# A two-layer graph kernel: the order of SyncE's pass, the group of VectorE's adds and the queue of the zeroing are changed

### Which function is being tuned?

```python
h = relu(layernorm(x));  x = x + layer0(h, node_vec1, src, dst, edge_attr_4, edge_attr_12)
h = relu(layernorm(x));  x = x + layer1(h, src, dst, edge_attr_64, edge_attr_4)

# a layer, in essence
hs   = linear(h)                       # per node
w    = mlp(edge_features)              # layer 0: 12 -> 100 -> 192 with silu; layer 1: 64 -> 224
msg  = products(w, hs[src], edge_attr) # per edge: scalar and vector parts
agg  = segment_sum(msg, dst, N)
out  = linear_skip(h) + linear_out(agg)
```

### What was edited?

In SyncE's pass the four stores of the sums move: in layer 1 they stand between the two edge loads, in layer 0 behind both edge loads and ahead of the load and the store of the split. The zeroing of layer 1's accumulator leaves SyncE's list and is issued by ScalarE, one pass later. VectorE adds the two halves of a tile in group 1 instead of group 0, and what follows on the tile in layer 0 moves back with it: the Newton steps from groups 1 and 2 to groups 2 and 3, the shift and the skip to group 0 of a later pass, ScalarE's norm from group 3 to group 0 of the pass after. The drains at the ends of the layers follow.

```diff
 # SyncE
                             def quad(i):
+                                more_edges = not isinstance(i, int) or (i + 1) * QUAD + 2 < NSUP
                                 if within(i - LAG, 0, NTILE):
                                     windows_stored(i - LAG)
                                     load_sums(i - LAG)
-                                if within(i + 1, 0, NQUAD):
-                                    load_edges(i + 1, 0)
-                                    if not isinstance(i, int) or (i + 1) * QUAD + 2 < NSUP:
-                                        load_edges(i + 1, 1)
+                                load_edges(i + 1, 0)
+                                if n == 0 and more_edges:
+                                    load_edges(i + 1, 1)
+                                if within(i - 1, 0, NQUAD):
+                                    for j in range(QUAD):
+                                        store_sums(i - 1, j)
+                                if n == 1 and more_edges:
+                                    load_edges(i + 1, 1)
                                 if n == 0 and within(i + 3, 0, NQUAD):
                                     load_split(i + 3)
                                 if n == 0 and within(i + 2, 0, NQUAD):
                                     store_split(i + 2)
-                                if within(i - 1, 0, NQUAD):
-                                    for j in range(QUAD):
-                                        store_sums(i - 1, j)
-                                if within(i - LAG, 0, NTILE):
-                                    zero_next(i - LAG)
                                 if within(i - LAG - 1, 0, NTILE):
                                     store_tile(i - LAG - 1)
...
 # ScalarE
+                            def zero_next(t):
+                                act.dma_start(acc[1][:, tile_rows(t), :].rearrange("h p f -> p h f"),
+                                              zero[0:TR, :].unsqueeze(1).broadcast_to([TR, 2, F])).then_inc(sums_zero1, 16)
...
-                                    if n == 0 and j == 3 and within(i - LAG, 0, NTILE):
-                                        node_norm(i - LAG)
+                                    if n == 0 and j == 0 and within(i - LAG - 1, 0, NTILE):
+                                        node_norm(i - LAG - 1)
+                                    if n == 0 and j == 3 and within(i - LAG - 1, 0, NTILE):
+                                        zero_next(i - LAG - 1)
...
 # VectorE
-                                    if within(t, 0, NTILE) and j == 0:
+                                    if n == 0 and j == 0 and within(t - 1, 0, NTILE):
+                                        node_shift(t - 1)
+                                    if now and j == 1:
                                         add_half(t, 0)
-                                    if node and j in (1, 2):
-                                        node_rstd(t, 4 * j - 4)
-                                    if node_before and j == 3:
+                                    if node and j >= 2:
+                                        node_rstd(t, 4 * j - 8)
+                                    select(i + (j + 1) // QUAD, (j + 1) % QUAD)
+                                    if n == 0 and j == 0 and within(t - 2, 0, NTILE):
                                         node_skip(t - 2)
-                                    if node and j == 3:
-                                        node_shift(t)
-                                    select(i + (j + 1) // QUAD, (j + 1) % QUAD)
-                                    if within(t, 0, NTILE) and j == 0:
+                                    if now and j == 1:
                                         add_half(t, 1)
...
                                     multiply(i, j)
-                                    if node and j == 0:
+                                    if node and j == 1:
                                         node_stats(t)
```

More of the change, by code:

```diff
@@ L911, in store_tile @@
                                     sp.dma_start(out[tile_rows(t), :], x1_tile(t)).then_inc(e.tile_out, 16)
[L913 to L916, removed]
                             def edges_first():
@@ L962, in drain @@
                                     store_sums(NQUAD - 1, j)
-                                for t in range(last - 2, last + 1):
-                                    zero_next(t)
                                 windows_stored(last)
@@ L996, in _ @@
                         layers = [layer(L0), layer(L1)]
[L998 to L1001, removed]
                         with sp.If(is_windowed(sp)):
                             layers[0][0]()
-                            zero_rest()
                             layers[0][1]()
@@ L1320, in windowed @@
                                 if n == 0:
+                                    node_norm(t - 3)
                                     node_transposed_out(t - 3)
@@ L1329, in windowed @@
                                 if n == 0:
+                                    for u in range(t - 3, t + 1):
+                                        zero_next(u)
                                     node_norm(t - 1)
@@ L1362, in tile @@
                             def tile(t):
+                                zero_next(t)
                                 node_norm(t)
@@ L1376, in _ @@
                         act.dma_start(X1[:, :].rearrange("p (t f) -> p t f", f=F), xs[0:TAIL0, :].rearrange("(t p) f -> p t f", p=TR)).then_inc(x1_in, 16)
+                        for h in range(2):
+                            rest = (ROWS - TAIL0) // 3
+                            act.dma_start(acc[1][h, TAIL0:ROWS, :].rearrange("(p k) f -> p k f", k=3),
+                                          zero[0:rest, :].unsqueeze(1).broadcast_to([rest, 3, F])).then_inc(sums_zero1, 16)
                         layers = [layer(L0), layer(L1)]
@@ L1488, in quad @@
                                 t = i - LAG
-                                node = n == 0 and within(t, 0, NTILE)
-                                node_before = n == 0 and within(t - 2, 0, NTILE)
+                                now = within(t, 0, NTILE)
+                                node = n == 0 and now
                                 for j in range(QUAD):
@@ L1503, in quad @@
-                                    select(i + (j + 1) // QUAD, (j + 1) % QUAD)
-                                    if within(t, 0, NTILE) and j == 0:
+                                    if now and j == 1:
                                         add_half(t, 1)
-                                    if node and j in (1, 2):
-                                        node_rstd(t, 4 * j - 3)
+                                    if node and j >= 2:
+                                        node_rstd(t, 4 * j - 7)
@@ L1508, in quad @@
                                     multiply(i, j)
-                                    if node and j == 0:
+                                    if node and j == 1:
                                         node_stats(t)
-                                    if node and j in (1, 2):
-                                        node_rstd(t, 4 * j - 2)
+                                    if node and j >= 2:
+                                        node_rstd(t, 4 * j - 6)
                                     if within(g + QUAD, 0, NSUP):
@@ L1514, in quad @@
                                         indices(g + QUAD, j)
-                                    if node and j == 0:
+                                    if node and j == 1:
                                         node_moments(t)
-                                    if node and j in (1, 2):
-                                        node_rstd(t, 4 * j - 1)
+                                    if node and j >= 2:
+                                        node_rstd(t, 4 * j - 5)
                                     scale(g + 1, (j + 1) % QUAD)
@@ L1538, in drain @@
                                 if n == 0:
+                                    node_shift(t - 3)
                                     node_skip(t - 4)
```

### What did one profiled run look like?

How to read it: one execution, slowest core, us unless ns; L and a number is a source line. 1 busy time by engine, 2 the same in 40 slices (tenths; PEclk the granted TensorE clock), 3 DMA queues, 4 the chain that set the end, 5 groups by cost and what they waited for, 6 DMA issues and landing times.

```text
span 3259.1 us, 76054 instructions
## 1 busy us (share of the span) xinstructions
PE 2423.1 (74%) x20252; PEld 1703.8 (52%) x20252; DVE 1508.0 (46%) x5133; ACT 1257.3 (39%) x6585; POOL 1667.0 (51%) x1719
## 2 busy tenths in 40 slices
PE   7867888888887888887786767767676676766766
PEld 5645556565555556565554444444444444444444
DVE  3445555555555555555454434444343443434443
ACT  3334444444444444444343333333333333333333
POOL 3165555555555555555364545445454444544543
PEclk9978888888888888888788887888888888887888
DMA  6453333333333333333232222222222222222222
GB/s 178 130 135 94 91 92 91 91 92 90 91 92 90 92 92 92 92 92 92 64 86 68 68 71 65 69 67 70 69 66 70 67 69 69 66 72 67 69 67 54
DMA packets 268829, 272.26 MB, mean 84 GB/s; under 512 B 88528, under 2 KB 230985, under 8 KB 268655
## 3 DMA queue, kind: packets, MB, share of 16 engines
q0 software_dynamic: 82976, 147.77, 18.3%
q1 hardware_dynamic: 173223, 119.90, 13.3%
q10 hardware_dynamic: 12584, 4.04, 0.6%
HBM read 219.47 MB, written 52.05 MB: 83 GB/s over the span
## 4 chain that ended last, share of the span: by engine, by line
PE 42%; SPq 18%; issue 15%; DMA 13%; DVE 5%; DVEq 1%; ACT 1%; ACTq 0%; POOL 0%; POOLq 0%
PE aps L804 16%; DMA accin<-acc 8%; SPq L876 7%; PE wps L784 7%; PE tps L824 7%; SPq L880 6%; PE wps L782 4%; DMA acc<-sums 4%; DVE Pr L791 3%; PE tps L1109 2%; PE tps L825 2%; PE hps L777 1%; SPq L871 1%; DMA X<-xs 1%; SPq L915 1%
## 5 line engine op out<-in xcount | busy, mean ns | idle before, releaser
L1032 POOL DMA_INDIRECT G<-table,idx x1662 | 1630.1, 981 | 1450.4 <-DVE idx L1414 1018.3
L804 PE MATMUL aps<-Pr,S 128*32 128x160 f32 (+1 forms) x13296 | 869.1, 392 | 671.7 <-DVE Pr L791 642.1
L804 PEld LDWEIGHTS aps<-Pr,S 128*32 128x32 f32 x13296 | 511.9, 126 | 917.3 <-issue 849.5
L1248 ACT ACTIVATE agg_sb<-aps 128x64 f32<-128x64 f32 x554 | 122.1, 220 | 1241.5 <-PE aps L804 1238.1
L793 DVE TENSOR_TENSOR Pr<-wps,G 128x384 f32<-128x384 f32 x554 | 305.4, 551 | 582.6 <-PE wps L784 304.6
L791 DVE TENSOR_TENSOR Pr<-wps,G 128x288 f32<-128x288 f32 x1385 | 549.7, 446 | 0.0
L784 PE MATMUL wps<-tp_sb,query 64*128 64x224 f32 x1662 | 425.8, 393 | 0.0
L1402 DVE TENSOR_TENSOR S<-eq,meta_sb 128x384 f32<-128x384 f32 x554 | 308.9, 558 | 169.0 <-PE aps L804 153.6
L782 PE MATMUL wps<-fc_sb,hid 100*128 100x192 f32 x1662 | 383.6, 375 | 0.0
L784 PEld LDWEIGHTS wps<-tp_sb,query 64*128 64x128 f32 x1662 | 315.7, 204 | 78.6 <-issue 58.2
L782 PEld LDWEIGHTS wps<-fc_sb,hid 100*128 100x128 f32 x1662 | 341.0, 226 | 0.2
(11 more groups left out here) (138 smaller groups left out, 1915.5 us busy)
## 6 DMA issues: line engine op xcount, KB each, us to landing
query<-query_t SPq DMA_DIRECT2D x139, 192.0 KB
G<-table,idx POOLq DMA_INDIRECT x1662
rad<-split_d SPq DMA_DIRECT2D x417, 54.0 KB
accin<-acc SPq DMA_DIRECT2D x138, 113.8 KB
acc<-sums SPq DMA_DIRECT2D x554, 20.0 KB
acc<-zero POOLq DMA_DIRECT2D x20, 400.0 KB, 3.7
acc<-zero SPq DMA_DIRECT2D x69, 113.8 KB
split_d<-rad_p SPq DMA_DIRECT2D x70, 108.0 KB
```

The costliest lines, as they stand in the source:

```text
L804: return nc.tensor.matmul(out_ap, s_ap, p_ap[:, cols], start=start, stop=stop, tile_position=tile)
L1032: pool.indirect_dma_start(out=G[:, j, c, :], out_offset=None, in_=table[n][:, :], in_offset=bass.IndirectOffsetOnAxis(ap=idx[:, j, c:c + 1 ...
```

### How long did it take before?

| | |
|---|---|
| median of three runs | 3266.42 us (3264.18 to 3267.52) |
| profiled execution, its own time | 3260.72 us |
| its span | 3259.1 us |
| busy, share of the span | PE 74%, POOL 51%, DVE 46%, ACT 39% |
| granted TensorE clock, mean | 0.838 |
| granted clock from 2503.80 to 2511.00 us (layer 1, start of a pass) | 0.53 |
| granted clock from 2511.00 to 2520.00 us (same pass, further on) | 1.00 |
| SyncE's queue from 2000 to 3200 us, waiting at L871 for PE's L784 | 725.1 us, 50 times, longest 16.0 us |
| VectorE from 2000 to 3200 us, waiting at L1437 for the load of `accin` | 414.9 us, 51 times |
| VectorE from 400 to 1600 us, waiting at L1435 for the load of `accin` | 264.1 us, 59 times |
| SyncE's queue from 400 to 1600 us, waiting for ScalarE's `sums` (L1271) | 231.5 us, 60 times |

### What happened to the run time?

The kernel now needs 26.4% less time.

The kernel took 2413.13 us (median of four runs, 2391.70 to 2429.37) against 3266.97 us before; that is 854 us less, and within the predicted range. The slowest of the four, 2429.37 us, counts as a run in a slower state, and the ratio of the fast runs alone is 0.736, with a 95% interval from 0.731 to 0.742.

What follows compares the result with a forecast made beforehand. A loop through DRAM bounds every pass; shortened, with GpSimd and TensorE near, it gives 15.8 us a pass. Savings of 320 us (layer 0) and 510 us (layer 1) give 3266 - 830 = 2436 us, range 2340 to 2630 us.

Steps and rivals of the forecast that it cites:

- Adding one group later takes a group out of the loop in both layers: VectorE's add in group 1: takes the whole of group 0, about 5 us, out of the loop in both layers.
- In layer 1 SyncE held the finished sums for 3.8 us at the second edge load: Layer 1: sums ready at 2515.13, stores start at 2518.97; the change takes those 3.8 us out.
- The parts add up: Total saving: 320 us over about 66 passes of layer 0 plus 510 us over 67 of layer 1, 830 us.
- the 0.53 at the start of a pass: Layer 1 before the change: TensorE's next sums after its 6.63 us wait take 2.79 us at granted clock 0.53.
- The sizes of the terms, layer 1: Layer 1's remaining loop: about 2.5 + 3.6 + 0.2 + 8.4 = 14.8 us; saving 7.6 us a pass.
- the stretch from the first store to the next add: Last term of layer 1's remaining loop, covering the stores and the tile's load: 8.4 us.
- The sizes of the terms, layer 0: Layer 0's remaining loop: about 15.2 us, the split's transfers standing behind the stores; saving 4.9 us a pass.
- GpSimd and TensorE come close: Near limits in each pass: GpSimd's 12 gathers 15.0 to 15.4 us, TensorE at full clock some 14 to 15 us.
- The danger named for layer 0: Late split delays edge loads, ScalarE's packs held up: layer 0 about 24 us a pass, total about 3290 us; slower 0.02.

### Why was the prediction right?

The main cause of the measured 854 us is that each pass was one closed loop: VectorE's add, the groups' sums, the output matmuls, the copy, four stores to DRAM, the load of the tile back and the next add. The change shortened that loop from 20.50 to 15.53 us a pass in layer 0 and from 23.88 to 15.42 us in layer 1. With the later adds alone the kernel took 2705 us, 562 us less than before. The prediction had this mechanism. It had no term for what the change does to TensorE's clock, and it was lucky there: in the kernel measured the clock rose from 0.83 to 0.99 in layer 0, but with the zeroing left on SyncE, a move that the prediction counted as nothing, it stayed at 0.81 and the kernel took 2561 us.

- **Adding one group later takes a group out of the loop in both layers.** Right. It is the larger part: alone it brought layer 0 to 15.23 us a pass and layer 1 to 20.45 us.
- **In layer 1 SyncE held the finished sums for 3.8 us at the second edge load.** Right. With the stores moved alone, layer 1's pass fell by 3.36 us, and with the stores and the adds moved it reached 15.5 us. The zeroing is no part of that, since SyncE issues it in layer 0 alone.
- **The parts add up.** In the total nearly, in each layer not. The order alone saved 127 us and the adds alone 562 us; both together, with the zeroing still on SyncE, saved 706 us, and moving the zeroing gave the last 148 us. But in layer 1 the order alone took 3.36 us off a pass, the adds alone 3.43 us, and both together 8.35 us, which is 1.6 us more than the sum. In layer 0 the order alone added 1.34 us, the adds alone took off 5.26 us, and both together took off 2.39 us, which is 1.5 us less than the sum. The two misfits nearly cancel. Both go with the clock. The granted clock in layer 1 was 0.92 with the order alone, 0.83 with the adds alone and 1.00 with both; in layer 0 it was 0.99 with the adds alone and 0.81 once the new order was put to them. For layer 0 this is shown: with dummy matmuls in TensorE's wait 2.17 us of the pass came back. For layer 1 it is argued from the clocks alone. That the clock is worth this much inside the loop is shown by the kernel before with dummy matmuls in TensorE's wait: it became 368 us faster, with the loop left as it was.
- **What each cut does to the clock.** The prediction read the 0.53 at the start of a pass and had no term of its own for it. Before the change the granted clock was 0.83 in both layers, and the first sum behind each wait took 2.79 us and not 1.50 us in layer 1. The Trainium skill (TensorE: Matmul & The Clock Gate, "HAM oscillation — how this bites in real kernels") describes a kernel that waits for a transfer once a tile and starts each tile at the low clock. The trace agrees: 0.53 at the start of a pass of layer 1 before the change, 1.00 further on. Each cut of the loop also shortens the wait. In the kernels without dummy matmuls, where TensorE waited 1.3 us a pass or less the clock was 0.99 or 1.00, and where it waited 2.1 to 6.7 us it was 0.81 to 0.92.
- **The sizes of the terms, layer 1.** The loop was put at 14.8 us and measured 15.7 us in the pass that was read, 15.4 us in the mean. The mis-sized term is the stretch from the first store to the next add: 8.4 us was forecast, and 9.5 us measured in that pass (9.2 us in the mean). The second edge load now stands in it, and the load of the tile itself took 2.89 us from its issue to the add instead of 2.26 us. The saving, forecast at 7.6 us a pass, was 8.46 us: the mean pass before was 23.88 us and not the 23.46 us of the one pass that was read, and the mean pass after was 15.42 us and not the 15.8 us forecast.
- **The sizes of the terms, layer 0.** The loop was put at 15.2 us and a pass measured 15.3 us, 15.53 us in the mean. The prediction gives no working for its 15.2 us. Of the way from the add to the first store, the group that was taken out was 4.23 us; another 1.8 us went mainly because TensorE no longer ran that stretch at the low clock. Without them the loop would be at about 17 us, by an estimate from these rows.
- **GpSimd and TensorE come close.** Right as near limits. For GpSimd, 12 x (0.94 + 0.30) is 14.9 us and not 15.0, but its gathers stood 1.25 us apart, which gives 15.0. As an addend to the pass it was small: with 8 gathers a pass in place of 12 the kernel took 2380 us, 33 us less, layer 0's pass fell by 0.25 us and layer 1's did not fall. TensorE was put at 14 to 15 us; the passes less its wait for the loop are about 14.2 us in layer 0 and 14.9 us in layer 1. The loop through DRAM still ends last, by 1.3 and 0.56 us.
- **The danger named for layer 0, the split's transfers behind the stores, is real.** With SyncE's new order alone, layer 0's pass rose from 20.50 to 21.84 us; put to the later adds, the new order took it from 15.23 to 18.11 us. What the prediction did not see is what the zeroing's move is worth. It let the zeroing leave SyncE's list and the split take its place, and counted nothing more. With the zeroing back on SyncE the kernel took 2561 us, 148 us more, all of it in layer 0. With TensorE kept busy there it took 2411 us with the zeroing still on SyncE. So in layer 0 the new order made the loop a little too long, TensorE's wait grew to 2.1 us in about every second pass, the clock fell behind it, and the move of the zeroing took back what the order had cost. The adds alone had already brought layer 0 to 15.23 us without either, 0.3 us a pass below the full change. The old order in layer 0 with the new one in layer 1 was not run.

### What carries over to other kernels?

When an engine waits once in every pass for the same thing, follow that wait around the whole loop to where it began, and move the user later or the producer's issue earlier; busy shares of 74% and less on every engine were the sign that a loop and not an engine set the pass. In an in-order list of DMA issues, a wait for a buffer that is needed a pass later must not stand ahead of a store that the next add needs. Where no store is held, as in layer 0, moving the stores forward only puts other transfers into the loop (1.34 us a pass more with the order alone). Count a wait of TensorE twice, once as itself and once for the clock behind it; dummy matmuls in the wait measure the second part in one run. And measure parts by layer: here two errors of 1.5 us a pass, one in each layer, cancelled in the total.

### What did the runs show of the hardware?

The zeroing takes 0.63 us of SyncE's list in layer 0 (it was issued at 718.18 us and the next transfer at 718.81 us) and became 2.6 us of a pass. With it back on SyncE, TensorE waited 2.32 us and then ran at a granted clock of 0.54 for the next 17.8 us, its level of 1.2 GHz for nearly all of it, although it was busy for 17.09 us of them. Such waits came in about every second pass; in the pass behind the one with the low clock it had no wait ahead of that sum. In after, with a mean wait of 1.3 us in layer 0 and 1.8 us at most, the clock mostly stayed at 2.4 GHz, but not always: three runs of the kernel took 2391.7, 2407.4 and 2418.8 us at mean granted clocks of 0.971, 0.961 and 0.958. The kernel with the zeroing on SyncE and dummy matmuls in layer 0 spread over 3 us only, at 0.983 in both runs. The change thus seems to stand near an edge where the clock falls in some passes and not in others. The length of the wait alone does not give the clock: in layer 1, waits of 4.2 us went with a mean of 0.92 (SyncE's new order alone) and waits of 3.1 us with 0.83 (the later adds alone).
